# Two attention and expert layers on one core: four of the second layer's experts computed for all tokens

## The chip, the cores and the metric

The kernel runs on one core of a Trainium2 chip. The metric is device time in microseconds (us) from launch to end, as the median of several runs. One further execution was profiled; its time stands beside the others in the table below.

## The reference

There are 1024 tokens of 256 values, in 8 batches of 128. Two layers follow each other. Each adds an attention to x and then adds an expert FFN (feed-forward network), with a normalisation ahead of each of the four. Cut to its core:

```python
x = x + long_convolution(norm(x), ctx)      # layer 0: 16 heads, a kernel over 256 steps
x = x + ffn0(norm(x))                       # 8 experts of 256, each token takes 2 of them
x = x + ctx + cross_attention(norm(x), ctx) # layer 1: latent width 64, softmax, a norm over all of it
x = x + ffn1(norm(x))                       # 32 experts of 128, each token takes 6; a shared expert of 256

# one expert e of ffn1, for a token t that chose it
h  = silu(t @ w1[e].T) * (t @ w3[e].T)
y += weight[t, e] * (h @ w2[e].T)
# the shared expert has the same form and takes every token
```

## The kernel before

It is written engine by engine, with semaphores by hand: a program for SyncE (SP, which issues most transfers), one each for GpSimd (POOL), ScalarE (ACT), VectorE (DVE) and TensorE (PE). What stands first in an engine's program runs first; a wait holds everything behind it on that engine.

An FFN `n` (0 or 1) is computed by rows. A router gives a mask of tokens and experts. DVE works out for each token and each of its `TOPK` choices `k` a slot in a scratch table `rows_s` in DRAM. POOL scatters the normalised rows there, with one indirect transfer for each `k` and batch: 2 times 8 for FFN 0, 6 times 8 for FFN 1 (line 665). Each expert has a chunk of `rows_s` (224 rows in FFN 1, 312 in FFN 0); unused rows must be empty, so SP writes empty rows there ahead of time (`empty_rows`, line 423). The chunk loop then takes a chunk at a time: SP loads its rows and the expert's weights (line 491); PE turns the rows (line 1524); ACT and DVE split rows and up-weights into a high and a low part (`xT_hi`/`xT_lo`, `w_hi`/`w_lo`); PE makes the gate and up products in three passes (lines 1431 to 1433) and the down product (line 1557); ACT scales it by the token's weight; POOL scatters the result to `y_s` (line 683), two indirect transfers for a chunk of FFN 1. At the end SP loads `y_s` back, once for each `k` (line 545), and DVE adds it to `x_sb`.

The loop runs turns of four units; with no expert over its chunk it runs 32 chunks in FFN 1, which is what the traced execution did. Chunk `c` waits for the scatter of choice `min(c, 5)`, and PE turns chunk `c + 2` ahead of computing `c`. In the first turn PE's program puts the turning of chunk 5 ahead of the products of chunk 4, so chunk 4 waits for the whole scatter.

Weights of chunks 11 to 22 (`PRE`) are loaded during the attention of layer 1 (lines 454 and 455, `pre_own` and others).

The shared expert of FFN 1 is computed for all tokens: `shared_up` and `shared_down` on PE, `shared_silu` on ACT, `shared_hid` on DVE, for two units (halves of its hidden width) and two halves of the tokens. Its weights are loaded after FFN 0 (lines 444 and 445), and split at the start of FFN 1, by ACT (line 773) and POOL (line 639). Its result comes out with hidden values on the partitions and is turned back (`yT`, line 1511).

Between FFN 0 and the attention of layer 1 the order is: POOL's last scatter of results; SP's loads of `y_s` (line 545); DVE's additions and statistics; POOL's `power(2)`, which makes the inverse deviations `rstd` (line 588); DVE's `shift` (line 962); ACT's normalisation into `h_sb` (line 743); then PE. ACT copies the theta product (line 873) ahead of that.

Of the kernel before, what the change touches and what calls it, by code (L numbers as in the profile page):

```python
# [29 lines left out]
MAXC = tuple(-(-(TOK * k // c + e) * u // 4) * 4 // u for k, e, u, c in zip(TOPK, EXPERTS, UPE, CHUNK))  # L30
# [4 lines left out]
ADDED = tuple(e - t for e, t in zip(EXPERTS, PER_TURN))  # L35

PRE = ((0, 0), (11, 23))
# [3 lines left out]
EARLY, INIT1 = 24, 12  # L41
TOEPS = 4
ROW = D + 4
NOWHERE = 1 << 24
LOWEST = -3.0e38
TAKEN = 9.0
PAD = -5.0


def build(nc, x_d, ctx_d, ctxr_d, filt_d, skip_d, wr_d, up0_d, down0_d, theta_d, theta_b_d, phi_d, phi_b_d, g_d, g_b_d,  # L50
# [11 lines left out]
    with ExitStack() as stack:  # L62
# [3 lines left out]
        def sem(name):  # L66
# [57 lines left out]
        main_row = [sb(f"main_row{i}", [P, e]) for i, e in enumerate(EXPERTS)]  # L124
        jump_row = [sb(f"jump_row{i}", [P, e]) for i, e in enumerate(EXPERTS)]
        jump = sb("jump", [P, E1])
        ids = sb("ids", [P, TOPK1 - BUFS, B], i32)
# [5 lines left out]
        pre_own = sb("pre_own", [P, PRES - 4, 3 * D])  # L133
# [5 lines left out]
            + [pre_own[:].rearrange("p e w -> p (e w)")[:, 0:B * D].rearrange("p (b d) -> p b d", d=D)]  # L139
# [27 lines left out]
        def pre_home(e):  # L167

            own, e = PRES - 4, e - PRE[1][0]
            if e < own:  # L170
                return pre_own[:, e]
            flat = (ctx_sb, thT)[(e - own) // 2][:].rearrange("p b d -> p (b d)")
            return flat[:, (e - own) % 2 * 3 * D:((e - own) % 2 + 1) * 3 * D]
# [4 lines left out]
        def scoped(name, shape, dt=f32):  # L178
# [62 lines left out]
        s_up_in, s_w_hi, s_w_split, s_g_done, s_u_done, s_silu, s_hid, s_down, yT_copied, y_turned = (sem(n) for n in (  # L241
            "s_up_in", "s_w_hi", "s_w_split", "s_g_done", "s_u_done", "s_silu", "s_hid", "s_down", "yT_copied",
            "y_turned"))
# [32 lines left out]
        MINT = [EXPERTS[n] * UPE[n] // 4 for n in range(2)]  # L276
# [63 lines left out]
        def gate_up(n, r):  # L340

            if n == 0:
                return bank[2 * r], bank[2 * r + 1]
            return bank[r][:, 0:CHUNK[1]], bank[r][:, CHUNK[1]:2 * CHUNK[1]]

        def turned(n, par):

            if n == 0:
                return banks[:, 4 * 512:6 * 512].rearrange("p (k c) -> p k c", k=KB)[:, :, 0:CHUNK[0]]
            return bank[2 + par][:, 0:KB * CHUNK[1]].rearrange("p (k c) -> p k c", k=KB)  # L350

        def y_home(n, par, t):

            first = 6 * 512 if n == 0 else (4 + par) * 512
            return banks[0:TILE[n], first + t * D:first + (t + 1) * D]

# [37 lines left out]
        X_ATT0, X_FFN0, X_ATT1, X_END = 4, 8, 12, 20  # L394
# [3 lines left out]
        def _(sp):  # L398
# [18 lines left out]


# [8 lines left out]
            INIT = MAXC[0] // (HEADS // 2 - 1)  # L427
            sp.wait_ge(pool_made, EMPTY_MADE)
            for i in range(1, HEADS // 2):
                for h in (2 * i + TOEPS - 2, 2 * i + TOEPS - 1):  # L430
                    if h < HEADS:
                        sp.wait_ge(conv_done, h - TOEPS + 1)
                        load_toeplitz(h)
                empty_rows(0, (i - 1) * INIT, INIT)

# [4 lines left out]
            for n in range(2):  # L440
                f, upe = ffns[n], UPE[n]
                if n == 1:
                    for u in range(2):
                        sp.dma_start(up_raw[u][:], up1_d[E1 + u]).then_inc(s_up_in, 16)
                        sp.dma_start(down_raw[u][:], down1_d[E1 + u]).then_inc(s_up_in, 16)
                    for c in range(EARLY, MAXC[1], INIT1):
                        empty_rows(1, c, INIT1)
                    for e in range(*PRE[1]):
# [5 lines left out]
                        sp.dma_start(pre_home(e)[:, 0:UP_W], up1_d[e]).then_inc(pre_in, 16)  # L454
                        sp.dma_start(pre_home(e)[:, UP_W:UP_W + D], down1_d[e]).then_inc(pre_in, 16)
# [7 lines left out]
                if n == 1:  # L463
                    sp.wait_ge(s_w_split, 2)
                rows = chunk_rows[n].rearrange("(c t p) w -> c p t w", t=TILES[n], p=TILE[n])

                def units(i, r, last):
# [6 lines left out]
                    if last:  # L474
# [4 lines left out]
                                         max_val=MAXC[n] * EXPERTS[n] ** 2 - 1)  # L479
                    return code % EXPERTS[n], (code // EXPERTS[n]) % EXPERTS[n], code // EXPERTS[n] ** 2  # L480

                def of_unit(w, e, part):
                    if isinstance(e, int):
                        return w[n][e * upe + part]
                    return w[n][bass.ds(e * upe + part, 1)].squeeze(0)
# [15 lines left out]
                if n == 1:  # L501
                    sp.wait_ge(s_down, 4)
# [70 lines left out]
        def _(pool):  # L573
# [43 lines left out]
            for n in range(2):  # L617

                c, first, last, add = CHUNK[n], ADDED[n], MAXC[n] - PER_TURN[n], EXPERTS[n] - PER_TURN[n]
                for table, step, base, base_last in ((main_row[n], c, 0, last * c),  # L620
# [3 lines left out]
                    nc.gpsimd.iota(table[:, add:EXPERTS[n]], pattern=[[step, PER_TURN[n]]], base=base_last,  # L624
                                   channel_multiplier=0, allow_small_or_imprecise_dtypes=True)
            nc.gpsimd.iota(ids[:], pattern=[[TOK, TOPK1 - BUFS], [P, B]], base=BUFS * TOK, channel_multiplier=1)
            nc.gpsimd.iota(staged[:, :, :, D + 1].bitcast(i32), pattern=[[P, B], [TOK, BUFS]], base=0,
                           channel_multiplier=1)
# [1114 lines left out]
```

## Time and profile before

| | |
|---|---|
| time, median of 3 runs | 435.92 us (432.44 to 436.17) |
| the profiled execution | 431.37 us, of which 429.6 us are the span of the trace |
| PE, DVE, POOL, ACT busy, share of the span | 66%, 57%, 52%, 41% |
| moved by the DMA engines | 80.56 MB, 188 GB/s on average |
| granted TensorE clock, mean | 0.827 of full speed |

The span runs from the first to the last instruction of the traced execution; the rest of its time lies around it. Busy shares are averages over stages of different kinds, so the argument goes stage by stage.

### The profile page before, as it was taken

What the parts mean: (1) busy time and instruction counts of PE and PEld (TensorE: products, weight loads), DVE (VectorE), ACT (ScalarE), POOL (GpSimd) and SP (SyncE); (2) the same over time, 40 slices, a digit from 0 to 9 for tenths busy, and PEclk for the clock granted to TensorE, in tenths of its full rate; (3) what the DMA queues carried; (4) which work ended last, traced back from release to release, by engine and by line L of the source; (5) the groups of instructions that cost most, each with busy time, mean ns of one, the idle gap of its engine ahead of it and who ended that gap; (6) DMA issues with size and microseconds to landing.
All of it is one profiled execution on the core that took longest, in us unless ns stands there. A gap on an engine that the chain in (4) does not pass through costs nothing.

```text
span 429.6 us, 5040 instructions
## 1 busy us (share of the span) xinstructions
PE 284.9 (66%) x1416; PEld 204.9 (48%) x1416; DVE 243.5 (57%) x659; ACT 174.2 (41%) x378; POOL 224.5 (52%) x253
## 2 busy tenths in 40 slices
PE   0899966302999994199927937621835999999700
PEld 0444433102898881065513514321734899998600
DVE  3599986631253531735667599515412576566367
ACT  1400005601356453156655651201422878877500
POOL 2577731177035555140054045777776677777840
PEclk9999995655899999588975887955866999999955
DMA  7566699323577514899853001343357965699598
GB/s 231 152 168 175 184 297 298 113 87 130 150 207 219 187 53 147 270 330 321 280 194 119 4 1 63 121 150 129 122 145 238 301 168 165 196 284 289 155 375 283
DMA packets 66062, 80.56 MB, mean 188 GB/s; under 512 B 7643, under 2 KB 55061, under 8 KB 66035
## 3 DMA queue, kind: packets, MB, share of 16 engines
q1 hardware_dynamic: 56547, 62.45, 48.8%
q0 software_dynamic: 7296, 16.93, 11.5%
q10 hardware_dynamic: 2192, 0.86, 0.8%
q8 instruction: 12, 0.20, 0.2%
q14 instruction: 15, 0.12, 0.1%
HBM read 43.70 MB, written 38.01 MB: 190 GB/s over the span
## 4 chain that ended last, share of the span: by engine, by line
PE 42%; POOL 16%; DVE 15%; DMA 11%; issue 10%; ACT 4%; POOLq 1%; SPq 0%; ACTq 0%; DVEq 0%
POOL rows_s L665 10%; PE banks L1557 7%; DMA y_s<-y_sb,place 5%; PE banks L1431 4%; PE banks L1432 4%; PE banks L1433 4%; PE banks L1412 3%; PE banks L1413 3%; PE banks L1414 3%; PE banks L1524 3%; POOL y_s L683 3%; PE banks L1444 2%; PE banks L1644 2%; PE banks L1624 2%; DMA rowbuf<-rows_s 2%
## 5 line engine op out<-in xcount | busy, mean ns | idle before, releaser
L683 POOL DMA_INDIRECT y_s<-y_sb,place x88 | 91.9, 1045 | 47.0 <-issue 25.5
L665 POOL DMA_INDIRECT rows_s<-staged,slot_i x64 | 64.1, 1001 | 28.1 <-issue 27.5
L1431 PE MATMUL banks<-xT_hi,w_hi 128*128 128x224 f32 (+1 forms) x192 | 64.6, 336 | 4.9 <-DVE w_lo L1241 4.5
L1524 PE MATMUL banks<-ident,rowbuf 112*128 112x112 f32 (+1 forms) x176 | 26.1, 281 | 48.7 <-DMA rowbuf<-rows_s 33.2
L1432 PE MATMUL banks<-xT_lo,w_hi 128*128 128x224 f32 (+1 forms) x192 | 57.3, 298 | 0.0
L1433 PE MATMUL banks<-xT_hi,w_lo 128*128 128x224 f32 (+1 forms) x192 | 57.2, 298 | 0.0
L826 ACT ACTIVATE xT_hi<-banks 128x448 fp32r<-128x448 f32 (+1 forms) x40 | 23.0, 574 | 55.0 <-PE banks L1524 53.7
L1557 PE MATMUL banks<-down_raw,hid 128*104 128x256 f32 (+1 forms) x176 | 44.4, 383 | 0.6 <-DVE hid L1263 0.6
L1524 PEld LDWEIGHTS banks<-ident,rowbuf 112*128 112x128 f32 (+1 forms) x176 | 20.4, 154 | 50.7 <-DMA rowbuf<-rows_s 19.9
L1431 PEld LDWEIGHTS banks<-xT_hi,w_hi 128*128 128x128 f32 x192 | 39.2, 204 | 10.5 <-DVE w_lo L1241 7.4
L743 ACT ACTIVATE h_sb<-x_sb,shift,rstd 128x256 f32<-128x256 f32 x24 | 12.6, 589 | 68.1 <-DVE shift L962 68.1
L1432 PEld LDWEIGHTS banks<-xT_lo,w_hi 128*128 128x128 f32 x192 | 39.2, 204 | 0.8
L840 ACT ACTIVATE y_sb<-banks,meta 112x256 f32<-112x256 f32 (+1 forms) x88 | 36.4, 472 | 7.2 <-PE banks L1557 6.8
L1433 PEld LDWEIGHTS banks<-xT_hi,w_lo 128*128 128x128 f32 x192 | 39.1, 204 | 0.0
L604 POOL TENSOR_TENSOR kv<-ctxr_sb 128x512 f32<-128x512 f32 x32 | 32.6, 1041 | 11.5 <-PE banks L1414 11.5
L853 ACT ACTIVATE silu_g<-banks 128x224 f32<-128x224 f32 (+1 forms) x48 | 18.3, 382 | 43.4 <-PE banks L1433 43.4
L1233 DVE COPY meta<-rowbuf 112x4 f32<-112x4 f32 (+1 forms) x40 | 7.6, 189 | 48.6 <-ACT xT_hi L826 36.1
L1557 PEld LDWEIGHTS banks<-down_raw,hid 128*104 128x104 f32 (+1 forms) x176 | 28.5, 176 | 6.3 <-DVE hid L1263 0.8
L1254 DVE COPY place<-meta 112x2 int32<-112x2 int32 (+1 forms) x40 | 7.7, 193 | 33.4 <-ACT silu_g L853 20.0
L1236 DVE TENSOR_TENSOR xT_lo<-banks,xT_hi 128x448 fp32r<-128x448 f32 (+1 forms) x40 | 26.1, 654 | 0.0
L588 POOL TENSOR_TENSOR rstd<-veps,minus_half 128x4 f32<-128x4 f32 x8 | 8.5, 1067 | 32.8 <-DVE veps L956 32.8
L1241 DVE TENSOR_TENSOR w_lo<-up_raw,w_hi 128x512 fp32r<-128x512 f32 x36 | 24.4, 683 | 0.0
(221 smaller groups left out, 571.5 us busy)
## 6 DMA issues: line engine op xcount, KB each, us to landing
rows_s<-empty SPq DMA_DIRECT2D x5, 2730.0 KB
up_raw<-in_up SPq DMA_DIRECT2D x38, 256.0 KB, 4.5
rowbuf<-rows_s SPq DMA_DIRECT2D x32, 227.5 KB, 3.2
down_raw<-in_down SPq DMA_DIRECT2D x38, 128.0 KB, 4.2
rows_s<-empty SPq DMA_DIRECT2D x7, 633.8 KB
rowbuf<-rows_s SPq DMA_DIRECT2D x8, 316.9 KB
toep<-filt_s SPq DMA_DIRECT2D x16, 128.0 KB, 3.0
h_sb<-y_s SPq DMA_DIRECT2D x4, 512.0 KB, 5.2
```

The source lines that it names most:

```text
L604: last = nc.gpsimd.tensor_tensor(kv[slot][:, blk].rearrange("p (b i j) -> p b i j", i=HD, j=HD), k, v, ALU.mult)
L665: nc.gpsimd.indirect_dma_start(out=rows_s, out_offset=bass.IndirectOffsetOnAxis(ap=slot_i[:, k, b:b + 1], axis=0), in_=staged[:, b, k % BU ...
L683: nc.gpsimd.indirect_dma_start(out=y_s[n], out_offset=bass.IndirectOffsetOnAxis(ap=place[slot][0:TILE[n], t:t + 1], axis=0), in_=y_sb[slot ...
L826: nc.scalar.activation(xT_hi[par][:, 0:KB * CHUNK[n]].rearrange("p (k c) -> p k c", k=KB), turned(n, par), ACT.Copy)\
L840: last = nc.scalar.activation(y_sb[slot][0:TILE[n], t], y_home(n, slot % 2, t), ACT.Copy, scale=meta[slot][0:TILE[n], t, 0:1])
L1236: nc.vector.tensor_tensor(xT_lo[par][:, cols].rearrange("p (k c) -> p k c", k=KB), turned(n, par), xT_hi[par][:, cols].bitcast(f32).rearra ...
L1241: nc.vector.tensor_tensor(w_lo[slot % 2][:], up_home(n, c, slot), w_hi[slot % 2][:].bitcast(f32), ALU.subtract).then_inc(f.w_split, 1)
L1431: nc.tensor.matmul(out, wh, xh, start=start, stop=False)
L1432: nc.tensor.matmul(out, wh, xl, start=False, stop=False)
L1433: return nc.tensor.matmul(out, wl, xh, start=False, stop=stop)
L1524: last = nc.tensor.transpose(turned(n, slot % 2)[:, k, t * TILE[n]:(t + 1) * TILE[n]], rowbuf[slot][0:TILE[n], t, k * P:(k + 1) * P], iden ...
L1557: last = nc.tensor.matmul(y_home(n, cslot % 2, t), hid[slot % 2][:, t * TILE[n]:(t + 1) * TILE[n]], down_home(n, c, slot), start=first_uni ...
```

## The change

`DENSE = (0, 4)`: FFN 0 keeps its chunks, and in FFN 1 the experts 0 to 3 are computed for all tokens, as the shared expert is. The other 28 keep a chunk each.

- The units computed for all tokens are now six: two of the shared expert and one for each of the four. Times two halves of the tokens, that is 12 passes in place of 4 (`HALVES`), spread over the scatter: `halves(first, end)` on DVE puts some between the choices `k`.
- The down product of these passes has tokens on the partitions, so nothing is turned back. DVE adds it to `x_sb`, for an expert with the token's weight (`add_sum`).
- A token that chose one of the four has fewer rows to scatter. Missing choices get a slot outside of the table and are dropped by a bounds check. Rows of `y_s` that nobody writes must be zero: `zero_y` has SP write zeros to four of the six parts of `y_s`.
- All six units are split ahead of the attention of layer 1: `high_units(1)` on ACT stands ahead of the theta copies, `split_units(1)` on POOL ahead of `power(2)`. Raw weights of the four experts pass through two buffers, so the third and fourth (units 4 and 5) are loaded once the first two are split.
- Four experts' weights are loaded during the attention (chunks 11 to 14) in place of twelve. PSUM banks change places in both FFNs.

```diff
+DENSE = (0, 4)
+SPARSE = tuple(e - d for e, d in zip(EXPERTS, DENSE))
+MAXC = tuple(-(-(TOK * k // c + e) * u // 4) * 4 // u for k, e, u, c in zip(TOPK, SPARSE, UPE, CHUNK))
...
-PRE = ((0, 0), (11, 23))
+PRE = ((0, 0), (11, 11 + 4))
-EARLY, INIT1 = 24, 12
+EARLY, INIT1 = 24, 8
...
+for n in range(2):
+    units, halves, sums = [], [], []
+    for e in ([] if n == 0 else [None]) + list(range(DENSE[n])):
+        parts = 2 if e is None or n == 0 else 1
+        for half in range(2):
+            halves += [(len(units) + p, half, len(sums), p == 0, p == parts - 1) for p in range(parts)]
+            sums.append((e, half))
+        units += [(e, p) for p in range(parts)]
...
+            def load_dense(n, units):
+                for u in units:
+                    e, part = UNITS[n][u]
+                    second = n == 1 and u >= SHARED + 2
+                    sp.dma_start(raw_home(n, u), (up0_d, up1_d)[n][e * UPE[n] + part]).then_inc(s_up_in if second else dense_in, 16)
+            def load_dense_down(n):
+                for u, (e, part) in enumerate(UNITS[n]):
+                    if e is not None:
+                        sp.dma_start(sum_down(n, u), (down0_d, down1_d)[n][e * UPE[n] + part]).then_inc(dense_in, 16)
+            def zero_y(n):
+                for k in range(min(DENSE[n], TOPK[n])):
+                    sp.dma_start((y0_s, y1_s)[n][k * TOK:(k + 1) * TOK].rearrange("(b p) d -> p b d", p=P),
+                                 empty[:, 0:D].unsqueeze(1).to_broadcast([P, B, D])).then_inc(rows_init, 16)
...
                     for u in range(2):
                         sp.dma_start(up_raw[u][:], up1_d[E1 + u]).then_inc(s_up_in, 16)
                         sp.dma_start(down_raw[u][:], down1_d[E1 + u]).then_inc(s_up_in, 16)
+                    sp.wait_ge(s_down, len(HALVES[0]))
+                    load_dense(1, range(SHARED, len(UNITS[1]))[0:2])
+                    load_dense_down(1)
+                    zero_y(1)
                     for c in range(EARLY, MAXC[1], INIT1):
                         empty_rows(1, c, INIT1)
+                    if DENSE[1]:
+                        sp.wait_ge(s_w_split, len(UNITS[0]) + SHARED + 2)
+                        load_dense(1, range(SHARED + 2, len(UNITS[1])))
...
+            def split_units(n):
+                first = count_of(UNITS, n)
+                for u in range(len(UNITS[n])):
+                    high, low = split_home(n, u)
+                    pool.wait_ge(s_w_hi, first + u + 1)
+                    nc.gpsimd.tensor_tensor(low, raw_home(n, u), high.bitcast(f32), ALU.subtract)\
+                        .then_inc(s_w_split, 1)
...
-                if n == 1:
-                    for u in range(2):
-                        pool.wait_ge(s_w_hi, u + 1)
-                        nc.gpsimd.tensor_tensor(w_lo[u][:], up_raw[u][:], w_hi[u][:].bitcast(f32), ALU.subtract)\
-                            .then_inc(s_w_split, 1)
                 power(1 if n == 0 else 3)
...
                 send(turns, 0, -1)
                 if n == 0:
+                    split_units(1)
                     power(2)
...
+            def high_units(n):
+                if n == 1:
+                    act.wait_ge(s_up_in, 64)
+                for u in range(len(UNITS[n])):
+                    if u == SHARED * n:
+                        act.wait_ge(dense_in, 16 * (2 * len(UNITS[0]) + (DENSE[1] + min(DENSE[1], 2)) * n))
+                    if n == 1 and u == SHARED + 2:
+                        act.wait_ge(s_up_in, 32 * SHARED + 16 * (DENSE[1] - 2))
+                    nc.scalar.activation(split_home(n, u)[0], raw_home(n, u), ACT.Copy).then_inc(s_w_hi, 1)
...
+                high_units(1)
                 act.wait_ge(par_in, 160)
                 for c in range(4):
                     act.wait_ge(th_done, c + 1)
...
+                after = ((0, 2), (0, 2, 3, 6, 8, 10))[n]
                 for k in range(TOPK[n]):
+                    if k:
+                        halves(after[k - 1], after[k])
                     if k == 1:
-                        if n == 1:
-                            shared_hid(0)
-                            shared_hid(1)
                         chunk_table()
...
+                for q in range(1, len(HALVES[n])):
+                    shared_up(q)
+                    if q < len(HALVES[n]) - 1:
+                        shared_down(q - 1)
```

Three places show what moved. The first is SP's program after FFN 0, from the last loads of results on (`yT<-y_s`; `empty` is the source of empty rows and zeros, `in_up` and `in_down` are weights in DRAM). Before:

```order
L545 DMA yT<-y_s 128x2x256 x4
L444 DMA up_raw<-in_up 128x512
L445 DMA down_raw<-in_down 128x256
L444 DMA up_raw<-in_up 128x512
L445 DMA down_raw<-in_down 128x256
L423 DMA rows_s<-empty 112x24x260 x3
L454 DMA pre_own<-in_up 128x512
L455 DMA pre_own<-in_down 128x256
```

And SP's program now, at the same place:

```order
L628 DMA yT<-y_s 128x2x256 x4
L519 DMA up_raw<-in_up 128x512
L520 DMA down_raw<-in_down 128x256
L519 DMA up_raw<-in_up 128x512
L520 DMA down_raw<-in_down 128x256
L475 DMA up_raw<-in_up 128x512 x2
L481 DMA dense_down<-in_down 128x256 x4
L487 DMA y_s<-empty 128x8x256 x4
L497 DMA rows_s<-empty 112x16x260 x4
L475 DMA up_raw<-in_up 128x512 x2
```

Four writes of zeros have come in ahead of the empty rows, and the last two weight loads of the four experts (units 4 and 5) stand behind both.

The second is POOL's program between FFN 0's last scatter of results and the attention. Before:

```order
L683 DMA y_s<-y_sb,place 2048x256 x3
L588 TENSOR_TENSOR rstd<-veps,minus_half 128x4 x2
L699 TENSOR_TENSOR x_sb<-x_sb,ctx_sb 128x2048
L705 TENSOR_TENSOR rstd<-veps,minus_half 64x4
L711 TENSOR_TENSOR tx<-tx,gamma_sb 64x512
```

And POOL's program now:

```order
L775 DMA y_s<-y_sb,place 2048x256 x3
L720 TENSOR_TENSOR w_lo<-up_raw,w_hi 128x512 x2
L720 TENSOR_TENSOR dense_lo<-up_raw,dense_hi 128x512 x4
L671 TENSOR_TENSOR rstd<-veps,minus_half 128x4 x2
L792 TENSOR_TENSOR x_sb<-x_sb,ctx_sb 128x2048
```

Six splits of weights stand ahead of the two `rstd` operations of `power(2)`.

The third is ACT's program from FFN 0's last results on, as it is now; before, `thT` followed on `y_sb` directly:

```order
L939 ACTIVATE y_sb<-banks,meta 104x256 x3
L868 ACTIVATE w_hi<-up_raw 128x512 x2
L868 ACTIVATE dense_hi<-up_raw 128x512 x4
L973 ACTIVATE thT<-banks,theta_b 64x512 x4
L836 ACTIVATE h_sb<-x_sb,shift,rstd 128x256 x6
```

The high parts of all six units stand ahead of the theta copies and of the normalisation.

## Rows read from the trace of the kernel before

**Rows 1.** Windows by stage: us, busy time by engine, PE clock, DMA share, GB/s.
```profile
167.00:180.20 13.20, 0.00 (x0) 0.00 (x0) 7.44 (x18) 0.12 (x1) 2.72 (x3) 0.68 0.79 251
...
260.60:328.50 67.90, 33.21 (x141) 24.08 (x141) 27.84 (x76) 13.62 (x28) 52.01 (x53) 0.73 0.41 132
328.50:404.30 75.80, 74.95 (x554) 68.93 (x552) 46.78 (x137) 58.90 (x137) 55.33 (x61) 0.98 0.76 227
```
**Rows 2.** Timeline of SP's queue after FFN 0: start, us, instruction.
```profile
174.02 0.47 SPq L444 DMA_DIRECT2D up_raw<-in_up  x1
...
175.95 16.87 SPq L423 DMA_DIRECT2D rows_s<-empty  x3
192.87 10.02 SPq L454 DMA_DIRECT2D pre_own<-in_up  x1
```
**Rows 3.** Line 454, twelve loads of up-weights: times from issue to landing.
```profile
DMA to landing us min/median/max: 3.2/4.5/13.2
```
**Rows 4.** DMA issues between 174 and 232 us: KB each, us to landing.
```profile
rows_s<-empty SPq DMA_DIRECT2D x3, 2730.0 KB
...
pre_own<-in_down SPq DMA_DIRECT2D x8, 128.0 KB, 4.2
```
**Rows 5.** Windows, columns as in rows 1: the empty rows, and two stretches of the chunk loop.
```profile
181.00:204.00 23.00, 21.59 (x90) 12.89 (x91) 10.76 (x32) 13.71 (x36) 5.52 (x2) 0.83 1.07 326
...
346.00:371.00 25.00, 25.00 (x196) 23.62 (x195) 17.16 (x49) 20.88 (x49) 18.64 (x19) 1.00 0.60 169
377.00:393.00 16.00, 15.45 (x117) 14.01 (x116) 9.23 (x30) 12.81 (x30) 12.67 (x17) 1.00 0.98 307
```
**Rows 6.** Timeline of POOL around the attention.
```profile
178.49 1.42 POOL L588 TENSOR_TENSOR rstd<-veps,minus_half 128x4 f32<-128x4 f32 x1 [9.88 <-DVE veps L956]
...
228.56 2.49 POOL L639 TENSOR_TENSOR w_lo<-up_raw,w_hi 128x512 fp32r<-128x512 f32 x2 [4.64 <-ACT w_hi L773]
231.01 1.02 POOL L588 TENSOR_TENSOR rstd<-veps,minus_half 128x4 f32<-128x4 f32 x1
```
**Rows 7.** Timeline of ACT around the attention.
```profile
180.21 2.07 ACT L743 ACTIVATE h_sb<-x_sb,shift,rstd 128x256 f32<-128x256 f32 x4 [13.09 <-DVE shift L962]
...
227.87 1.13 ACT L773 ACTIVATE w_hi<-up_raw 128x512 fp32r<-128x512 f32 x2
232.33 2.08 ACT L743 ACTIVATE h_sb<-x_sb,shift,rstd 128x256 f32<-128x256 f32 x4 [3.33 <-DVE shift L962]
```
**Rows 8.** Timeline of DVE after the attention.
```profile
229.51 0.34 DVE L956 TENSOR_SCALAR veps<-mv 128x4 f32<-128x4 f32 x1
```
**Rows 9.** POOL's groups from 260 us on: busy us, mean ns, idle before.
```profile
L683 POOL DMA_INDIRECT y_s<-y_sb,place x64 | 64.9, 1013 | 23.2 <-issue 17.1 <-ACT y_sb L840 5.4 <-POOL tick L680 0.8
L665 POOL DMA_INDIRECT rows_s<-staged,slot_i x48 | 48.1, 1002 | 19.4 <-issue 18.7 <-ACT y_sb L840 0.3 <-DVE staged L1221 0.3
```
**Rows 10.** Timeline of PE during the scatter.
```profile
268.05 0.79 PE L1431 MATMUL banks<-hT_hi,w_hi 128*128 128x512 f32 x1
...
271.93 1.98 PE L1483 MATMUL banks<-hid,down_raw 128*128 128x512 f32 x4 [0.56 <-DVE hid L1198]
...
327.82 0.98 PE L1524 MATMUL banks<-ident,rowbuf 112*128 112x112 f32 x4 [5.13 <-DMA rowbuf<-rows_s]
328.48 0.54 PE L1431 MATMUL banks<-xT_hi,w_hi 128*128 128x224 f32 x1
```
**Rows 11.** Timeline of POOL: first and last of the 48 scatters of FFN 1.
```profile
260.65 1.34 POOL L665 DMA_INDIRECT rows_s<-staged,slot_i  x1 [5.03 <-issue]
...
322.13 0.96 POOL L665 DMA_INDIRECT rows_s<-staged,slot_i  x1 [0.30 <-issue]
```
**Rows 12.** Timeline of ACT in the chunk loop, two chunks that follow each other.
```profile
339.59 0.36 ACT L853 ACTIVATE silu_g<-banks 128x224 f32<-128x224 f32 x1 [0.41 <-PE banks L1433]
...
342.18 0.36 ACT L853 ACTIVATE silu_g<-banks 128x224 f32<-128x224 f32 x1 [0.41 <-PE banks L1433]
```
**Rows 13.** The chain that ended last: a down product in the chunk loop.
```profile
345.67 0.87 PE banks L1557 x4
```

More of the change, by code:

```diff
@@ L44 @@
 NOWHERE = 1 << 24
+OUTSIDE = 1 << 22
 LOWEST = -3.0e38
@@ L132, in build @@
         staged = sb("staged", [P, B, BUFS, ROW])
-        pre_own = sb("pre_own", [P, PRES - 4, 3 * D])
+        dense_hi = [sb(f"dense_hi{i}", [P, UP_W], f32r) for i in range(4)]
+        dense_lo = [sb(f"dense_lo{i}", [P, UP_W], f32r) for i in range(4)]
+        dense_down = [sb(f"dense_down{i}", [P, D]) for i in range(4)]
         empty = sb("empty", [P, ROW])
@@ L275, in build @@
         MAXT = [MAXC[n] * UPE[n] // 4 for n in range(2)]
-        MINT = [EXPERTS[n] * UPE[n] // 4 for n in range(2)]
+        MINT = [SPARSE[n] * UPE[n] // 4 for n in range(2)]
         FIXED = [MINT[n] - 2 for n in range(2)]
@@ new lines, in halves @@
+                def halves(first, end):
+                    for q in range(first, min(end, len(HALVES[n]))):
+                        shared_hid(q)
+                        if q >= 2:
+                            add_sum(q - 2)
+                gs = g[:, :, DENSE[n]:EXPERTS[n]]
+                copies = min(TOPK[n], BUFS)
+                link(nc.vector.tensor_tensor(staged[:, :, 0:copies, D + 1].bitcast(i32),
+                                             ids[:, 0:copies].rearrange("p k b -> p b k"),
+                                             missing[:].unsqueeze(2).to_broadcast([P, B, copies]), ALU.add))
@@ L1245, in _ @@
                 low_parts(0, 1, 0)
+                for q in range(max(len(HALVES[n]) - 2, 0), len(HALVES[n])):
+                    add_sum(q)
                 def step(i, r, first, last):
@@ L1465, in shared_up @@
                 def shared_up(q):
-                    u, half = q // 2, q % 2
-                    pe.wait_ge(s_w_split, u + 1)
+                    unit, half, _, _, _ = HALVES[n][q]
+                    done = count_of(HALVES, n) + q
+                    pe.wait_ge(s_w_split, count_of(UNITS, n) + unit + 1)
+                    high, low = split_home(n, unit)
                     cols = slice(half * HALF, (half + 1) * HALF)
-                    for m, done in enumerate((s_g_done, s_u_done)):
+                    for m, signal in enumerate((s_g_done, s_u_done)):
@@ L1479, in shared_down @@
                 def shared_down(q):
-                    u, half = q // 2, q % 2
-                    pe.wait_ge(s_hid, q + 1)
-                    for k in range(KB):
-                        last = nc.tensor.matmul(bank[2 * k + half][:], down_raw[u][:, k * P:(k + 1) * P],
-                                                hid[q % 2][:], start=(u == 0), stop=(u == 1))
+                    unit, half, i, first_part, last_part = HALVES[n][q]
+                    pe.wait_ge(s_hid, count_of(HALVES, n) + q + 1)
@@ L1485, in shared_down @@
+                    if i >= 2 and first_part:
+                        pe.wait_ge(sum_added, count_of(SUMS, n) + i - 1)
+                    for b in range(4):
+                        last = nc.tensor.matmul(sum_home(half, b), hid[q % 2][:, b * P:(b + 1) * P], sum_down(n, unit),
+                                                start=first_part and b % 2 == 0, stop=last_part and b % 2 == 1,
+                                                skip_group_check=True)
                     last.then_inc(s_down, 1)
-                if n == 1:
-                    pe.wait_ge(lgT_copied, 4)
+                pe.wait_ge(lgT_copied, 2 * n + 2)
@@ L1565, in _ @@
                     turn_rows(0, 1, 0)
+                for q in range(max(len(HALVES[n]) - 2, 0), len(HALVES[n])):
+                    shared_down(q)
+                pe.wait_ge(s_silu, count_of(HALVES, n + 1))
+                pe.wait_ge(s_u_copied, count_of(HALVES, n + 1))
                 def turn_later(i, r):
```

230 lines of the change are left out of this document (132 added, 98 removed).

## The prediction

> **What bounds the kernel now.** The windows by stage come first [rows 1]. Three stages bear on the change. From 167 to 180.2 us PE does nothing and POOL and ACT hardly anything: FFN 0's results are written and read back, and what ends the wait is DVE's last statistics. POOL's rstd starts as soon as they are there (released by veps), and ACT's normalisation follows at 180.21 us [rows 6, 7]. So at this point the whole kernel hangs on POOL and ACT being free. From 260.6 to 328.5 us POOL is busy for 52 of 67.9 us and PE for 33: this is the scatter, 48 instructions one behind the other from 260.65 to 323.1 us [rows 11], with a mean of 1.0 us busy and some 0.3 us between them [rows 9]. PE waits for it: at 327.82 us it turns chunk 5 after an idle time that a load of scattered rows ended, and only then comes chunk 4, at 328.48 us [rows 10]. From 328.5 to 404.3 us PE is busy for 74.95 of 75.8 us; ACT's silu follows from chunk to chunk after 2.59 us [rows 12]. POOL is nearly as full there (55 us, and gaps). Thus the scatter by POOL and then the chunk loop by PE set the second half, and an engine that stands still at 180 us delays everything after it.
>
> **The change part by part.** All times are made against the profiled execution (431.37 us, span 429.6), which lies 4.6 us under the median.
>
> *Four chunks fewer: -10.2 us.* 28 chunks remain of 32. At 2.59 us each PE saves 10.4 us [rows 12]; POOL saves 8 of 64 results to scatter, with some 0.95 us and a gap of 0.3 each, 10.0 us [rows 9]. Both engines set this stage, so the saving is the smaller or a little more: 10.2.
>
> *Twelve passes for all tokens in place of four: 0, with an end at +14.* A pass costs PE 12 products and a down product. In the last of the four passes now, the span from its first product to the down product that follows it is 3.9 us (268.05 to 271.93) [rows 10], of which under 3.2 are products; the new down product of four times 256 columns is like one in the loop, 0.87 us [rows 13]. So about 3.9 us a pass. Two are begun ahead of the scatter; ten more from some 262 us are 39 us, to 301, and with DVE's sums and the choices that it must make in between I estimate 305 to 310. Chunks 0 to 3 then need 10.4 us, to 320. Chunk 4 could not start ahead of 328.48 us anyway [rows 10], since the scatter covers it. If PE ran at half its clock, passes would cost nearly twice as much, 7 us: ten of them would end at 332, and chunk 4 would start at about 342, +14. The stretch of 346 to 371 us shows the full clock while PE is filled [rows 5], so I take 0.
>
> *The scatter itself: 0, with an end at -7.* There are still 48 instructions. On average one choice in eight falls to the four experts (4 of 32) and is dropped. The results' scatter has a bounds check already and costs 1013 ns against 1002 without [rows 9], so a check is worth nothing that shows. If the time fell with the rows, it would be 62.4/8 = 7.8 us; the end is -7.
>
> *Weights in the loop: +1.5, between 0 and +5.* Only four chunks instead of twelve have their weights ahead. Where they do, the DMA engines' share is 0.60, where they don't 0.98, with PE at 15.45 of 16 us [rows 5]: 0.55 us are lost in some six chunks, 0.1 each. 13 late chunks (15 to 27) make 1.3, and the loop has less rest in between to catch up: 1.5.
>
> *Small steps.* One more link on DVE ahead of the first choice in each FFN, at most 0.34 each like the small step in [rows 8]: +0.4. POOL no longer splits two units ahead of the fourth normalisation: its rstd started at 231.01 us, right behind the splits, while its input was there at 229.85 [rows 6, 8]. That is 1.2 us for the first half; the second half comes through DVE, so -0.8.
>
> *The splits ahead of the attention: +44.5 us.* This is the term that decides. ACT now makes six high parts ahead of the theta copies and the normalisation, POOL six low parts ahead of rstd. The last two need units 4 and 5, which SP loads only after POOL has split the first four, and behind everything that it has issued by then: four writes of zeros (4 times 1024 rows of 1024 bytes, 4.19 MB) and four of empty rows (32 chunks, 7168 rows of 1040 bytes, 7.46 MB). Such a load waits for the writes ahead of it: in the trace now three writes of 2730 KB [rows 4] are issued at 175.95 us, and the load behind them is issued at 192.87 us, occupies the queue for 10.02 us [rows 2] and lands 13.2 us after its issue [rows 3], at 206.1, where 4.5 is the median. From the first weight load (174.02) to there 9.43 MB went through. After the change, until units 4 and 5 have landed, it is 14.01 MB: shared units 0.79, two units 0.52, four down-weights 0.52, zeros 4.19, empty rows 7.46, units 4 and 5 0.52. The 4.57 MB more take 14.0 us at 326 GB/s [rows 5]. They land at 220.1 us. From there the chain is in the trace already, for two units: cast at 227.87, splits to 231.05, rstd, shift, normalisation at 232.33 us [rows 6, 7], 4.46 us. So the normalisation that started at 180.21 us starts at 224.7: +44.5. Nothing covers it; DVE, PE and the rest of POOL wait for rstd, and 36 us of the writes lie bare in front of it. Before, the same queue was filled beside the attention and nobody waited. Bounds: at 370 GB/s for the writes of 11.65 MB it would be 4.2 us less; at 300, 3.1 us more.
>
> The trace shows the 13.2 us behind the writes [rows 3]. The Trainium skill, "DMA: Bandwidth & Descriptors", section "Queues, rings and completion order", says why: transfers of one issuing engine share one ring on each DMA engine, whose descriptors are consumed in ring order. That speaks against this change, and the trace agrees; by it the sum is the one made here.
>
> Sum: 44.5 - 10.2 + 1.5 + 0.4 - 0.8 = +35.4 us. From 431.37 that is 466.8, from the median 471.3. I predict **470 us**, since a new set of runs may lie with the one or the other.
>
> **The rivals.**
>
> *The loads pass the writes; not slower.* Units 4 and 5 might land beside the writes, a load's usual time after their issue. Their issue needs four splits: the last down-weights are issued at about 178.6 us and land 4.2 us later [rows 4], two casts and two splits follow, to about 185.6. With 0.5 us for the first issue and the shortest landing, 3.2 us [rows 3], they are there at 189.3, the normalisation starts at 193.8, +13.6 in place of 44.5. With the other terms that is +4.5 on the execution, or 440 us beside the median, a hair over the 1% (4.4 us) that a measurement here can tell from no change; with the loop's term at its low end it is +3.0, 439 us, no change. So it is not slower if the loads land ahead of 189 us. For it: most loads land after 4.5 us even in traffic. Against it: the one case with writes ahead, 13.2 us. Half-way cases, landing at 205 us, give 455.
>
> The trace has no row of a load that passed a write. The same section of the Trainium skill also says that completion is not FIFO per issuing engine, a later transfer can finish first; followed to its end, that would be this rival and its 440 us.
>
> *The passes for all tokens become the bound.* The place is PE and DVE between 262 and 328 us. The choices 3 to 5 now stand behind passes on DVE; if a choice comes later than POOL has worked off the one before, the scatter stretches, and if PE runs at half its clock chunk 4 waits for the passes. Price: up to +14 on top, 480 to 485 us. For it: the clock's mean over the stage is 0.73 now [rows 1]. Against it: that is with PE idle for half of it, and I find some 8 us of slack.
>
> *The wait is there but the gain is larger*, by a cheaper scatter (-7) and faster writes (-4): 459 us.
>
> **How the numbers follow.** Forecast, with all terms as taken: 0.70, from 461 to 477. Larger gain: 0.10. Passes as the bound: 0.13. Loads pass the writes: 0.07, of which 0.03 go to the half-way cases and 0.04 to the full one (0.01 slower by over 1%, 0.02 within, 0.01 faster). The range reaches from the larger gain's 459, less 1, to the third rival's 483: 458 to 483. The predicted time is that of the forecast. All but 0.03 lie on the slower side: slower 0.97, same 0.02, faster 0.01.
>
> **What would show it.** Right: ACT's last two casts of `dense_hi` start near 220 us, with an idle time of some 30 us ahead of them that a DMA ended; PE is idle from 167 to about 225 us; the DMA engines are full through that stretch; the scatter takes about 62 us again, and 24 chunks of some 2.65 us follow on it. Wrong: if casts of units 4 and 5 start before 195 us, the queue was not what held them; if the wait is as long but the time is lower than 458, the second FFN gave back more than four chunks; if chunk 4 starts more than 3 us after the last scattered rows are loaded, the passes were the bound.

## The result, and the profile after

The changed kernel takes 470.12 us (median of 10 runs, 467.16 to 471.55) against 435.29 us for the kernel before in the same runs (10 runs, 431.60 to 438.47): a ratio of 1.083, 95% interval 1.078 to 1.087. The forecast was 470, between 458 and 483. The profiled execution of the changed kernel took 473.05 us with a span of 470.9. It lies 2.9 us above the median of its own runs, as that of before lies 3.9 us below the median of its ones; the two profiled executions therefore differ by 41.7 us (41.3 in span) where the medians differ by 34.8. A ratio, here and below, is that of the fast executions alone (one over 1.5% above the fastest of its kernel is left out), so it need not be the quotient of the medians, which take in all.

First the windows by stage of the kernel after (us, busy time and count of PE, weight loads, DVE, ACT and POOL, granted clock, DMA share, GB/s). They answer to [rows 1] and to the first window of [rows 5].

```profile
180.20:225.00 44.80, 0.00 (x0) 0.00 (x0) 0.82 (x3) 2.77 (x5) 4.97 (x4) 0.50 0.95 298
181.00:191.00 10.00, 0.00 (x0) 0.00 (x0) 0.06 (x1) 2.30 (x4) 4.97 (x4) 0.50 1.08 380
190.00:215.00 25.00, 0.00 (x0) 0.00 (x0) 0.00 (x0) 0.00 (x0) 0.00 (x0) 0.50 1.04 315
219.50:224.50 5.00, 0.00 (x0) 0.00 (x0) 0.00 (x0) 0.00 (x0) 0.00 (x0) 0.50 0.36 111
...
311.00:374.00 63.00, 60.32 (x293) 50.80 (x294) 44.13 (x114) 22.95 (x42) 48.23 (x48) 0.97 0.36 116
382.00:443.00 61.00, 60.91 (x460) 56.35 (x459) 37.66 (x112) 48.66 (x113) 45.06 (x50) 0.98 0.85 262
```

In the 44.8 us after 180.2 PE does nothing at all, and for 25 us of them no engine does anything, while the DMA engines are full. Next SP's queue in that stretch (start, us, instruction), which answers to [rows 2]:

```profile
177.08 0.91 SPq L475 DMA_DIRECT2D up_raw<-in_up  x2
178.03 1.99 SPq L481 DMA_DIRECT2D dense_down<-in_down  x4
180.06 7.60 SPq L487 DMA_DIRECT2D y_s<-empty  x4
187.70 21.27 SPq L497 DMA_DIRECT2D rows_s<-empty  x4
209.01 10.54 SPq L475 DMA_DIRECT2D up_raw<-in_up  x2
```

The zeros and the empty rows are issued first, over 28.9 us, and the loads of units 4 and 5 come behind them at 209.01; the queue is occupied by these two for 10.54 us. ACT's timeline answers to [rows 7]; the brackets hold the idle time ahead and what ended it:

```profile
184.50 1.15 ACT L868 ACTIVATE dense_hi<-up_raw 128x512 fp32r<-128x512 f32 x2 [1.84 <-DMA dense_down<-in_down]
224.53 1.15 ACT L868 ACTIVATE dense_hi<-up_raw 128x512 fp32r<-128x512 f32 x2 [38.88 <-DMA up_raw<-in_up]
225.58 2.39 ACT L973 ACTIVATE thT<-banks,theta_b 64x512 f32<-64x512 f32 x4
229.02 2.07 ACT L836 ACTIVATE h_sb<-x_sb,shift,rstd 128x256 f32<-128x256 f32 x4 [1.05 <-DVE shift L1062]
...
283.13 2.07 ACT L836 ACTIVATE h_sb<-x_sb,shift,rstd 128x256 f32<-128x256 f32 x4 [3.40 <-DVE shift L1062]
```

And the waits between 180 and 230 us (who waited for whom: total, times, longest):

```profile
DVE shift L1062 <- POOL rstd L671: 47.8, 1, 47.8
ACT dense_hi L868 <- DMA up_raw<-in_up: 38.9, 1, 38.9
POOL dense_lo L720 <- ACT dense_hi L868: 38.0, 2, 37.5
```

One load holds ACT, ACT holds POOL's low parts, POOL's rstd stands behind these, and DVE waits for rstd. The chain that ended last (start, us, step) runs through the writes:

```profile
187.70 2.99 SPq L497
...
202.33 6.64 SPq L497
209.01 8.71 SPq L475
217.76 6.74 DMA up_raw<-in_up
225.23 2.48 POOL dense_lo L720 x2
227.72 1.01 POOL rstd L671
```

The rest of the kernel lost little and gained what was to be gained. POOL's first and last scatter of rows, against [rows 11]:

```profile
311.44 1.26 POOL L756 DMA_INDIRECT rows_s<-staged,slot_i  x1 [4.90 <-ACT staged L913]
...
373.39 0.97 POOL L756 DMA_INDIRECT rows_s<-staged,slot_i  x1 [0.30 <-ACT y_sb L939]
```

Its 48 instructions take 62.9 us from the first to the end of the last, where before it was 62.4. ACT's silu shows the passes for all tokens (128x512), the chunks ahead of the last scatter and the loop (128x224), against [rows 12]:

```profile
328.54 0.60 ACT L902 ACTIVATE silu_g<-banks 128x512 f32<-128x512 f32 x1 [2.54 <-PE banks L1577]
333.07 0.60 ACT L902 ACTIVATE silu_g<-banks 128x512 f32<-128x512 f32 x1 [2.53 <-PE banks L1577]
...
374.10 0.36 ACT L952 ACTIVATE silu_g<-banks 128x224 f32<-128x224 f32 x1
382.49 0.36 ACT L952 ACTIVATE silu_g<-banks 128x224 f32<-128x224 f32 x1 [1.50 <-PE banks L1577]
...
391.02 0.36 ACT L952 ACTIVATE silu_g<-banks 128x224 f32<-128x224 f32 x1 [0.40 <-PE banks L1577]
393.60 0.36 ACT L952 ACTIVATE silu_g<-banks 128x224 f32<-128x224 f32 x1 [0.41 <-PE banks L1577]
...
443.18 0.36 ACT L952 ACTIVATE silu_g<-banks 128x224 f32<-128x224 f32 x1 [0.49 <-PE banks L1577]
```

In the kernel before, chunk 4's silu and the last one were:

```profile
331.40 0.36 ACT L853 ACTIVATE silu_g<-banks 128x224 f32<-128x224 f32 x1 [1.50 <-PE banks L1433]
...
403.35 0.36 ACT L853 ACTIVATE silu_g<-banks 128x224 f32<-128x224 f32 x1 [0.49 <-PE banks L1433]
```

Chunk 4's silu comes 71.05 us after the first scatter (382.49 - 311.44); before it was 70.75 (331.40 - 260.65). From there to the last silu it is 60.69 us for 24 chunks, before it was 71.95 us (331.40 to 403.35) for 28. So the span's 41.3 us are: +48.8 at the normalisation (229.02 for 180.21; 1.0 of it is there already when FFN 0's last results are scattered), +2.0 in the attention up to the fourth normalisation (54.11 us for 52.12), 0.0 from there to the first scatter, +0.3 to chunk 4, -11.3 in the loop, +1.5 behind the last silu.

### The profile page after: what moved, and what is told of

Same layout as the page of the kernel before. It is cut to its first block, busy times and chain, and to the rows that moved or that the text cites. A ratio compares the mean times of both kernels' runs of the same rounds, so it can differ in the third digit from the quotient of the medians.

```text
span 470.9 us, 5296 instructions
## 1 busy us (share of the span) xinstructions
PE 309.0 (66%) x1496; PEld 226.5 (48%) x1496; DVE 253.2 (54%) x681; ACT 174.8 (37%) x374; POOL 223.6 (47%) x250
## 4 chain that ended last, share of the span: by engine, by line
PE 48%; DVE 15%; SPq 10%; DMA 9%; issue 7%; POOL 6%; ACT 4%; POOLq 1%; ACTq 0%; DVEq 0%
PE banks L1695 6%; PE banks L1575 5%; PE banks L1577 5%; PE banks L1576 5%; SPq L497 4%; POOL y_s L775 3%; PE banks L1556 3%; PE banks L1557 3%; PE banks L1632 3%; PE banks L1558 3%; DMA y_s<-y_sb,place 3%; PE banks L1662 3%; SPq L475 2%; PE banks L1588 2%; PE banks L1789 2%
## 5 line engine op out<-in xcount | busy, mean ns | idle before, releaser
L775 POOL DMA_INDIRECT y_s<-y_sb,place x80 | 85.2, 1065 | 43.0 <-ACT y_sb L939 21.4
L1575 PE MATMUL banks<-xT_hi,w_hi 128*128 128x224 f32 (+1 forms) x176 | 58.2, 331 | 5.4 <-DVE w_lo L1381 3.5
L1576 PE MATMUL banks<-xT_lo,w_hi 128*128 128x224 f32 (+1 forms) x176 | 51.7, 294 | 0.0
L1577 PE MATMUL banks<-xT_hi,w_lo 128*128 128x224 f32 (+1 forms) x176 | 51.7, 294 | 0.0
L1695 PE MATMUL banks<-down_raw,hid 128*104 128x256 f32 (+1 forms) x192 | 49.4, 388 | 0.9 <-DVE hid L1405 0.9
L1752 PE MATMUL banks<-h_sb,phi_sb 128*64 128x512 f32 x8 | 5.3, 830 | 61.5 <-ACT h_sb L836 61.5
L1575 PEld LDWEIGHTS banks<-xT_hi,w_hi 128*128 128x128 f32 x176 | 34.9, 198 | 10.6 <-issue 4.9
L687 POOL TENSOR_TENSOR kv<-ctxr_sb 128x512 f32<-128x512 f32 x32 | 32.6, 1041 | 11.8 <-PE banks L1558 11.8
L1576 PEld LDWEIGHTS banks<-xT_lo,w_hi 128*128 128x128 f32 x176 | 34.9, 198 | 0.7
L1577 PEld LDWEIGHTS banks<-xT_hi,w_lo 128*128 128x128 f32 x176 | 34.9, 199 | 0.0
L1752 PEld LDWEIGHTS banks<-h_sb,phi_sb 128*64 128x64 f32 x8 | 1.3, 184 | 65.5 <-DVE x_sb L1426 62.4
L1373 DVE COPY meta<-rowbuf 112x4 f32<-112x4 f32 (+1 forms) x36 | 6.8, 189 | 36.9 <-ACT xT_hi L925 25.3
L930 ACT ACTIVATE w_hi<-up_raw 128x512 fp32r<-128x512 f32 x40 | 24.7, 624 | 0.0
```

What stands on the lines that cost most here:

```text
L687: last = nc.gpsimd.tensor_tensor(kv[slot][:, blk].rearrange("p (b i j) -> p b i j", i=HD, j=HD), k, v, ALU.mult)
L775: nc.gpsimd.indirect_dma_start(out=y_s[n], out_offset=bass.IndirectOffsetOnAxis(ap=place[slot][0:TILE[n], t:t + 1], axis=0), in_=y_sb[slot ...
L930: nc.scalar.activation(w_hi[slot % 2][:], up_home(n, c, slot), ACT.Copy).then_inc(f.w_hi_made, 1)
L1575: nc.tensor.matmul(out, wh, xh, start=start, stop=False)
L1576: nc.tensor.matmul(out, wh, xl, start=False, stop=False)
L1577: return nc.tensor.matmul(out, wl, xh, start=False, stop=stop)
```

## Experiments

The theory: the changed kernel is slower because the third normalisation waits for the splits of units 4 and 5, these wait for their weights, and the weights wait until SP's earlier writes have drained; what the second FFN gives back is about four chunks at the loop's pace. Rivals: the time is in the splits themselves or in FFN 1's passes for all tokens, or the writes disturb everything, wherever the loads stand.

**The two loads ahead of the writes.** Only SP's order changes.

```diff
                     load_dense_down(1)
-                    zero_y(1)
-                    for c in range(EARLY, MAXC[1], INIT1):
-                        empty_rows(1, c, INIT1)
                     if DENSE[1]:
                         sp.wait_ge(s_w_split, len(UNITS[0]) + SHARED + 2)
                         load_dense(1, range(SHARED + 2, len(UNITS[1])))
+                    zero_y(1)
+                    for c in range(EARLY, MAXC[1], INIT1):
+                        empty_rows(1, c, INIT1)
```

> Only SP's order is changed: the loads of units 4 and 5 stand ahead of the zeros and the empty rows, all splits stay where they are. Theory (the loads wait behind the writes): the first four splits end at about 187.7 us as in the changed kernel, the two loads are issued then and land some 5 us later, at 193, and the first normalisation of the attention starts at about 197.5 us in place of 229.0, 31.5 less: 438.6 us, within 1% of the kernel before. Rival 1 (six splits on ACT and POOL and full DMA engines cost the time, wherever the loads stand): 465 to 470 us. Rival 2 (the passes for all tokens cost the time in the second FFN): 470 us.

Measured: 437.55 us, ratio to before 1.006 (1.001 to 1.010). ACT in this kernel:

```profile
191.09 1.15 ACT L868 ACTIVATE dense_hi<-up_raw 128x512 fp32r<-128x512 f32 x2 [5.72 <-DMA up_raw<-in_up]
195.59 2.07 ACT L836 ACTIVATE h_sb<-x_sb,shift,rstd 128x256 f32<-128x256 f32 x4 [1.06 <-DVE shift L1062]
```

The same bytes, splits and passes, and 32.6 us less than the changed kernel; the normalisation comes 33.4 us earlier (229.02 to 195.59). It was the place of the loads behind the writes, neither the passes nor the writes as such. All this traffic goes through SP's one queue, and no run issues the two loads from another engine; whether they would have passed the writes from there is open.

**Buffers of their own.** Units 4 and 5 get raw buffers that nothing else uses, so all six loads are issued ahead of the writes and no split has to be awaited in between. The splits stay ahead of the attention.

```diff
+        raw_more = [sb(f"raw_more{i}", [P, UP_W]) for i in range(2)]
...
-                return up_raw[2 + u % 2][:]
+                return raw_more[u - 4][:] if u >= 4 else up_raw[u][:]
...
-                    load_dense(1, range(SHARED, len(UNITS[1]))[0:2])
+                    load_dense(1, range(SHARED, len(UNITS[1])))
                     load_dense_down(1)
                     zero_y(1)
                     for c in range(EARLY, MAXC[1], INIT1):
                         empty_rows(1, c, INIT1)
-                    if DENSE[1]:
-                        sp.wait_ge(s_w_split, len(UNITS[0]) + SHARED + 2)
-                        load_dense(1, range(SHARED + 2, len(UNITS[1])))
...
```

> Units 4 and 5 get raw buffers of their own, so that all six units are loaded at once ahead of the writes; the splits stay ahead of the attention. Theory: nothing waits for the queue any more, POOL's six splits run through at 1.24 us each from about 182 to 190.2 us, the normalisation starts at 191.5, 37.5 less than in the changed kernel: 432.6 us. What is left against the 180.2 of the kernel before, 11 us, is the price of the splits themselves in that place, and it eats the four chunks that are saved. Rival 1 (the splits, not the queue): 465 us or more. Rival 2 (passes in the second FFN): 470 us.

Measured: 435.86 us, ratio 1.000 (0.996 to 1.004); 3 us more than expected. POOL in this kernel:

```profile
187.64 2.48 POOL L718 TENSOR_TENSOR dense_lo<-raw_more,dense_hi 128x512 fp32r<-128x512 f32 x2
190.09 1.04 POOL L669 TENSOR_TENSOR rstd<-veps,minus_half 128x4 f32<-128x4 f32 x1
```

Rstd stands directly behind the last split, and the normalisation follows at 191.43 us as expected: 11 us behind that of before, all of it the six splits and the loads of their weights. Where the 3 us over the expectation lie isn't settled: the trace's span is 36.9 us under the changed kernel's, near the 37.5 expected, with a loop 3.8 us longer (64.44) and the attention and the end each some 2 us shorter. By the medians, what the four chunks give back just pays for the splits.

**Twice the zeros.** The changed kernel writes eight parts of zeros instead of four ahead of the two loads, the four added ones to rows that nothing reads.

```diff
-                for k in range(min(DENSE[n], TOPK[n])):
+                for k in list(range(min(DENSE[n], TOPK[n]))) + list(range(6, 10)) * n:
...
```

> The changed kernel with eight parts of zeros written in place of four (the four more go to rows that nobody reads): 4.19 MB more ahead of units 4 and 5, nothing else. Theory: at the 315 GB/s that the changed kernel shows there, 13.3 us more until they land, and all of it on the time: 483.4 us. If the loads did not wait for the writes, the 13 us would lie beside the attention: 470 us.

Measured: 485.13 us, ratio 1.107 (1.094 to 1.120), 15.0 us above the changed kernel. ACT in this kernel:

```profile
239.49 1.15 ACT L868 ACTIVATE dense_hi<-up_raw 128x512 fp32r<-128x512 f32 x2 [54.78 <-DMA up_raw<-in_up]
243.99 2.07 ACT L836 ACTIVATE h_sb<-x_sb,shift,rstd 128x256 f32<-128x256 f32 x4 [1.05 <-DVE shift L1062]
```

The normalisation moved by 15.0 us too (13.3 were expected): 4.19 MB at 280 GB/s. This rate is an average of what changed: the zeros went at 371 GB/s (181 to 199 us), and the empty rows behind them at 299 (202 to 225), where the changed kernel has 314. So the bytes ahead in the queue came out again as delay of the normalisation. For the whole time four runs say less: by the ratios (1.107 against 1.083) the rise is about 10 us, with 5 to 16 inside the interval.

**Splits behind phi.** The kernel with buffers of its own, and besides POOL's splits behind the context sum and ACT's high parts behind the copies of phi.

```diff
-                    split_units(1)
                     power(2)
                     wait_normed(pool, 2, B)
                     pool.wait_ge(ctx_in, 16)
                     nc.gpsimd.tensor_tensor(x_sb[:], x_sb[:], ctx_sb[:], ALU.add).then_inc(ctx_added, 1)
+                    split_units(1)
...
-                high_units(1)
                 act.wait_ge(par_in, 160)
...
+                high_units(1)
                 def exps(b):
```

> As with buffers of their own for units 4 and 5, and besides the splits leave the chain: POOL makes them after it has added ctx to x_sb, ACT makes the high parts after the phi copies, ahead of the exponentials. Theory: the normalisation starts at 181.2 us as it did in the kernel before (less than 48 us of delay left), ACT's six casts take the 3.5 us for which it waited there: 470.1 - 47.8 = 422 us, up to 425 if the casts delay the exponentials; that is 3% under the kernel before and what four chunks fewer and the shorter way through the shared expert are worth. Rival 2 (the passes for all tokens cost what they save): 435 us, as the kernel before.

Measured: 425.43 us, ratio 0.975 (0.969 to 0.982): faster than both kernels, and 0.4 us above the upper end of what was expected. Run once more beside the experiment below:

> The kernel with splits behind phi once more, on the chip of the run without passes for all tokens, so that the two can be set beside each other: 425.4 us, within 1%.

It gave 426.20 us, ratio 0.975 (0.970 to 0.981). POOL in the first of these two runs:

```profile
180.46 1.42 POOL L669 TENSOR_TENSOR rstd<-veps,minus_half 128x4 f32<-128x4 f32 x1 [10.03 <-DVE veps L1053]
184.27 1.01 POOL L669 TENSOR_TENSOR rstd<-veps,minus_half 128x4 f32<-128x4 f32 x1 [2.38 <-DVE veps L1053]
191.16 2.50 POOL L718 TENSOR_TENSOR w_lo<-up_raw,w_hi 128x512 fp32r<-128x512 f32 x2
```

Rstd is released by DVE again, as in [rows 6], and the splits follow where POOL otherwise waited (its next rstd, at 217.89 us, still has 19.25 us of idle time ahead of it). Between this kernel and the changed one lies only where the six units are loaded and split: 44.7 us by the medians (470.12 - 425.43), 46.7 by the ratios, and 46.8 at the normalisation in the traces (229.02 - 182.19).

**No expert for all tokens.** On the kernel with splits behind phi, FFN 1 computes only its shared expert for all tokens (four passes) and has 32 chunks again.

```diff
-DENSE = (0, 4)
+DENSE = (0, 0)
...
-EARLY, INIT1 = 24, 8
+EARLY, INIT1 = 24, 12
```

> The kernel of the run before this one (all six units loaded ahead of the writes into buffers of their own, their splits behind phi and the context sum), with no expert computed for all tokens in FFN 1: four passes in place of twelve, and 32 chunks by rows in place of 28. Theory (four chunks fewer are worth a chunk's pace each, and the eight passes lie under the scatter): four chunks at 2.59 us more, 10.4, and some 0.5 for their weights loaded in the loop, less 1 for four splits fewer beside the attention: 425.4 + 10 = 435.5 us. Rival (the passes hold the loop up, so that taking them out gives back part): the end of the passes now lies 50 us behind the first scatter; if chunks 0 to 3 and the turns of rows behind them wait on that, some 4 to 8 us come back and it is 428 to 432.

Measured: 433.38 us (four runs, 428.23 to 436.14), ratio 0.984 (0.977 to 0.990). This lies between the theory and the rival, with runs far apart, so it was run again:

> The same kernel as the run without passes for all tokens, whose four times lay between 428.2 and 436.1 us, with more rounds. If four chunks are worth their pace, 10 us above the kernel with splits behind phi (425.4 and 426.2): 435 to 436. If the passes that it leaves out gave some of it back, 430 to 432. In its profile the silu of chunk 4 should start 9 to 10 us after the last scatter of rows in either case, if the scatter alone sets it.

Measured: 436.10 us (12 runs), ratio 1.008 (1.005 to 1.011). The medians put four chunks at 7 to 11 us, the ratios to before at 4 to 14, so the times alone don't tell theory from rival. The traces do. The last scatter of rows (POOL) and ACT's silu from chunk 4 to the last, in the second of these runs and then in the second run with splits behind phi:

```profile
328.08 0.97 POOL L754 DMA_INDIRECT rows_s<-staged,slot_i  x1 [0.30 <-issue]
337.57 0.36 ACT L948 ACTIVATE silu_g<-banks 128x224 f32<-128x224 f32 x1 [1.50 <-PE banks L1574]
...
410.29 0.36 ACT L948 ACTIVATE silu_g<-banks 128x224 f32<-128x224 f32 x1 [0.49 <-PE banks L1574]
```

```profile
324.63 0.97 POOL L754 DMA_INDIRECT rows_s<-staged,slot_i  x1 [0.30 <-issue]
334.24 0.36 ACT L948 ACTIVATE silu_g<-banks 128x224 f32<-128x224 f32 x1 [1.50 <-PE banks L1574]
...
397.35 0.36 ACT L948 ACTIVATE silu_g<-banks 128x224 f32<-128x224 f32 x1 [0.49 <-PE banks L1574]
```

Chunk 4 comes 9.5 us after the last scatter's start with four passes and 9.6 us after it with twelve, and the 48 scatters take 62.6 and 62.3 us: the eight passes cost nothing here. The loop takes 72.72 us for 28 chunks and 63.11 us for 24, 9.6 us apart; four times the pace of 2.585 is 10.3.

## Why the prediction was right

*Splits ahead of the attention, +44.5.* Right in mechanism, and close in size: taking the splits away again is worth 44.7 to 46.8 us, as above, and the traces of before and after are 48.8 apart at this point. In the trace the normalisation comes at 229.02 us, 4.3 us behind the 224.7 forecast, and the difference is in the landing (217.76 + 6.74 = 224.50 us instead of 220.1): the loads begin 1.1 us later (175.14 instead of 174.02), and the remaining 3.3 us are the drain, which did not go at the one rate of 326 GB/s [rows 5] that the sum carried. The zeros went faster (380 GB/s from 181 to 191 us), the empty rows behind them slower (314 from 191 to 214), and over the last 5 us ahead of the cast, with nothing behind the two loads in the queue, the DMA engines moved 111 GB/s (windows above). What those 5 us fell short of 326 is worth 3.3 us; the other differences about cancel. From the cast to the normalisation it took 4.49 us, forecast 4.46. Every step that was named is in the chain of waits.

*Four chunks fewer, -10.2, and weights in the loop, +1.5.* Together -8.7 were forecast and -11.3 measured in the two traces. The chunk's pace is unchanged (2.58 us), so four are 10.3. Over its pace the loop lost 60.69 - 22 x 2.585 - 2.19 = 1.6 us, and the kernel before, by the same sum with 26 steps and 2.20, lost 2.5; so in this pair fewer weights ahead cost nothing. But this pair is a favourable one. The loop of 24 chunks takes 60.69 to 64.44 us in the six traces of kernels with 28 chunks in all, 62.45 in the mean, and the one of 28 took 71.95 us before and 72.72 without the passes (second run). The last has as few weights ahead as the changed kernel, so four chunks alone are 72.72 - 62.45 = 10.3 us, as forecast, and fewer weights ahead 0.8 (72.72 - 71.95), where +1.5 was forecast; against a spread of 3.8 us between traces of like kernels the second number can't be told from chance. (For POOL's part the prediction took 0.95 us a scatter; [rows 9] has a mean of 1.013, which makes 11.0 us of its 10.0 and leaves PE's 10.4 as the smaller.)

*Passes for all tokens, 0.* Right in its result, wrong in a number: a pass takes 4.53 us, not 3.9. The new down product is eight products of 128x256 and not four. PE in the changed kernel (start, us, instruction):

```profile
329.75 1.89 PE L1632 MATMUL banks<-dense_down,hid 128*128 128x256 f32 x8
331.28 0.58 PE L1575 MATMUL banks<-hT_hi,dense_hi 128*128 128x512 f32 x1
```

From its start to the next pass's first product it is 1.53 us, where the prediction had 0.87 [rows 13]. The passes end some 50 us after the first scatter instead of 44 to 49. They stayed covered: chunk 3's silu is at 374.10 and chunk 4's at 382.49 us, 8.39 us apart with a pace of 2.58, so 5.8 us were left, not 8. By so much the rival of the passes as the bound was missed. PE's granted clock over the scatter was 0.97, near the upper level, where it was 0.73 in [rows 1].

*The scatter, 0.* Right: 62.9 us and a mean of 1012 ns for the 48 instructions with the bounds check, against 62.4 and 1002 ns [rows 9]. That on average one choice in eight is dropped doesn't show.

*Small steps.* From the attention's output to the fourth normalisation it is 7.7 us and was 8.7, so the forecast of -0.8 for the splits that left is borne out (-1.0). The +0.4 for a link more on DVE doesn't show in FFN 1 (28.31 us from the fourth normalisation to the first scatter, before 28.32). That the attention as a whole came out 2.0 us longer wasn't forecast; the last section takes it up.

*The rivals.* No load passed the writes: the first kernel of the experiments, whose loads stand ahead of them, shows about what that would have given, 437.55 us, where 440 was worked out for the rival. The larger gain didn't come: the scatter was no cheaper, and of the writes only the zeros were faster, not the empty rows.

*Chance in the agreement.* The forecast stood between 466.8 (against the profiled execution) and 471.3 (beside the median), and the medians differ by 34.8 us where the sum was 35.4. The profiled executions differ by 41.7; 6.8 us of that lie between them and their medians (3.9 and 2.9). So the agreement to 0.1 us at 470 is in part luck, and the single terms were not hit as closely: in the traces the normalisation is 4.3 us over its term, the attention 2.8 and the end of the kernel 1.5, and the loop 2.6 under. Which of these the medians contain can't be told from one trace of each.

## What to carry to other kernels

A load that someone will wait for should be issued ahead of bulk writes on its queue, or get a buffer that lets it be: here 11.65 MB of writes ahead of two loads, 0.5 MB together, cost over 30 us. When work is added ahead of a step that an engine owes to all others, the price is not the work alone but all that the work has to wait for; the same work put into that engine's next idle stretch cost little (by the last section at most some 2 us, in place of 11), and only there did the four chunks saved become a gain of 2.5%. A gain and a loss in one change are best priced by moving the loss out of the way, not by adding up.

## What the runs showed that was not expected

The attention's length changes from one profiled execution to the next, and the DMA traffic beside it is not what orders it. From the third to the fourth normalisation, as windows like the first ones, these are: twice the zeros; before; the first run with splits behind phi; no expert for all tokens, second run.

```profile
243.99:295.16 51.17, 39.83 (x152) 21.66 (x152) 30.98 (x93) 30.01 (x73) 13.94 (x9) 0.80 0.18 57
180.21:232.33 52.12, 39.81 (x152) 21.69 (x152) 31.14 (x93) 31.15 (x75) 16.39 (x11) 0.79 0.78 247
182.19:236.00 53.81, 41.28 (x152) 22.63 (x152) 32.36 (x93) 33.12 (x79) 21.41 (x15) 0.79 0.92 294
180.94:236.90 55.96, 44.60 (x152) 23.96 (x152) 30.98 (x93) 31.04 (x75) 16.40 (x11) 0.71 0.65 200
```

The changed kernel has 54.1 us at a mean clock of 0.75 and a DMA share of 0.16, the loads ahead of the writes 53.6 at 0.75 and 0.77, buffers of their own 51.9 at 0.80 and 0.73. So in these runs full and nearly idle DMA engines go with about the same length at the same clock, and the length goes with the mean granted clock of PE. The 2 us of the changed kernel are thus no clear effect of the change. The two runs with splits behind phi are apart from this: 53.8 and 53.5 us at 0.79, some 1.5 us more than before at the same mean clock. They have six units' splits in this stretch and the fullest DMA engines; whether one of the two costs it, or only the place at which the clock was low, isn't separated here. Why the clock fell back to its lower level in the middle of the attention for longer in some executions is open.

While the writes drained, the issue of the loads itself was held. The view of line 475, which loads units 2 to 5, has this of the time from issue to landing:

```profile
DMA to landing us min/median/max: 5.0/5.9/12.4
```

Two of the loads took 0.91 us to issue ahead of the writes, and two 10.54 us behind them. So the delay of such a load is spread over the issues ahead of it (28.9 us for the writes), its own issue and its landing, and the last alone, at most 12.4 us, shows a third of the 38.9 us that ACT waited. With twice the zeros the issues ahead of the two loads took 43.4 us (19.06 and 24.36), 14.5 more, and the longest landing was again 12.0: the bytes that were added show in the issues alone.

The zeros drained at 371 to 380 GB/s and the empty rows at 299 to 335, in one queue and with full DMA engines both times. Their rows have 1024 and 1040 bytes; no run changes the one without the other, so the reason is open.
